# Attention block with causal maxima: the batches of maxima two steps earlier, and the maxima scaled where their row is copied

## The chip, the cores and the metric

The kernel runs on one core of a Trainium2 chip. The metric is the device time in microseconds (us) of one execution; lower is better. A core has five engines that run their own instruction queues and meet only at semaphores: TensorE (PE; its weight loads are shown as PEld), VectorE (DVE), ScalarE (ACT), GpSimd (POOL) and SyncE (SP, which only issues DMAs here).

## The reference, cut to what matters

```python
x = L0_attn_x                                   # [1, 2048, 128]
latent_kv = x @ w_kv_down                       # rank 128
k, v = split(latent_kv @ w_kv_up)               # 16 heads of 64
q = x @ w_q
att = softmax(causal(q k^T * 64 ** -0.5))       # per head, over the keys
x = layernorm(x + (att @ v) @ w_out)
x = layernorm(x + mixture_of_experts(x))        # 8 experts, top 2, hidden 256
```

The softmax subtracts the maximum of each row of scores. The change touches how and when the kernel finds these maxima. The experts and the two layer norms come after the part that is spoken of here.

## The kernel before

All 2048 x 2048 causal scores of a head are made twice: once roughly, to find the maximum of each row, and once exactly, transposed, for the exponential. f32 operands are split into a high and a low 16-bit part, and products are sums of matmuls of such parts.

**Units and steps.** A head is cut into 36 units of up to 512 columns of scores (`UNITS`; `NU` = 36), in four chunks of 512 queries (units 0 to 2, 3 to 9, 10 to 20, 21 to 35). Two heads make a pair of 72 steps, and eight pairs follow one another in a loop of seven iterations, with the first steps ahead of it and the last pair written out behind it. Steps 0 to 35 of a pair score its first head (head 0), steps 36 to 71 its second (head 1). In step n TensorE issues, in this order: the score of unit n+1 (L586 to L589), the first group of other work of the step, the high part of the context matmuls of unit n-1 (`pv_hi`, L605 and L606), a second group of work, the low part of the context matmuls of unit n-2 (`pv_lo`, L616), and any further groups. ScalarE takes the exponential of a unit (L840). The residue of the exponential (exact value less its 16-bit part, `prob_rest`) is made by VectorE (L1036) or by GpSimd (L1287); `LO_ON_POOL` shares the units out: up to step `FIRST_MAX` of a head 30% go to GpSimd, from there on all. Three steps after a chunk's last unit VectorE takes the reciprocal of its sums (L1041) and normalises it into `heads_out` (L1048). That frees one of the two accumulator banks, for which the second chunk after it waits.

**Other work** is laid out by step in `pair_work`, for the second head in the first 36 steps and for the next pair's first head in the last 36:
- `max`: ten batches of four rough score tiles (L539), one every `APART` = 3 steps from `FIRST_MAX` on. VectorE reduces each tile, diagonal ones by a masked custom operation with an accumulator read (L1005), others plainly (L1008). Batches 0, 2, 5 and 9 are diagonal and have widths 128, 256, 512 and 384 in this order.
- after batches 2 and 9 (`EARLY - 1` and the last) VectorE reduces half of the rows' maxima (`row_max`, L1027) and scales them to `neg_max` in f16 (L1029), with a wait on `max_step` between the two.
- `row` (steps `ROW_AT`): TensorE transposes half of the maxima (L546), VectorE copies the row to `max_rows` (L1018), and ScalarE's queue sends it by DMA into the score operands (L849), two steps later for the first half, one step later for the second (`ROW_COPY`). That DMA is issued ahead of ScalarE's next exponential.
- `v` (`V_AT`), `qk` (`QK_AT`, the next pair's) and `turn` (`TURNS`, transposes of finished heads, L551) are "split" items: TensorE computes into a work bank, ScalarE copies out the high part (L830), then VectorE the low part (L956), which frees the bank.

**Banks and order.** The four work banks go round: item number k uses bank k mod 4, and TensorE waits until the item four before it has freed the bank (L500 and L501). VectorE takes items in the order that `defer` makes: a split item is held back and put behind the first item of the next row that has one, or alone in the next row where that is empty.

```python
def defer(steps):
    for row in steps:
        mine, before = [], held
        for item in row:
            if not split: mine.append(item)
            if held: mine.append(held)
            held = item if split else None
        if held and held is before:
            mine.append(held); held = None
```

**DMAs.** When all scores of a head are done (and the projections of the next q and k are out), SyncE lays out the next operands for the maxima (three DMAs, L413 to L415), and after the second row has landed those for the scores (L420 to L422). Behind the second half of the second head's v, ScalarE's queue loads the next pair's weights `w_cur` (L833), for which the next first q waits (L519).

Of the kernel before, what the change touches and what calls it, by code (L numbers as in the profile page):

```python
# [17 lines left out]
F16 = mybir.dt.float16  # L18
# [5 lines left out]
P = 128  # L24
# [53 lines left out]

FIRST_MAX, APART = 9, 3
ROW_AT = (20, 40)
ROW_COPY = 2, 1
V_AT = (6, 7)
QK_AT = (13, 16, 19, 22, 25, 28, 31, 34)
TURNS = (13, 19, 31, 41)


LO_ON_POOL, _due = [], 0
# [160 lines left out]
def block_kernel(nc, x, w_kv_down, w_kv_up, w_q, w_out, W1, b1, W2, b2, Wg, bg, out):  # L250
    with ExitStack() as ctx:
# [37 lines left out]
        mask_qk = sb("mask_qk", [P, CH], BF16)  # L289
        part_max = sb("part_max", [P, NT, NCH])  # L290
        row_max = sb("row_max", [P, NT])
        neg_max = sb("neg_max", [P, NT], F16)
        max_rows = sb("max_rows", [NT // 2, P], F16)
        recip = sb("recip", [P, 2, TPC])

# [188 lines left out]
        def _(pe):  # L484
# [11 lines left out]
            def do_work(whole, item, p):  # L496

                w, dst = item.work, work_bank[item.bank]
                kind = w[0]
                if item.turn > 0:  # L500
                    pe.wait_ge(work_free[item.bank], whole[item.bank] + item.turn)  # L501
                if kind == "x":
                    pe.wait_ge(in_x[w[1]], DMA)
                    if w[1] == 0:
                        pe.wait_ge(consts, 5)
                    for j in range(TPC):
                        last = nc.tensor.transpose(dst[:, j * P:(j + 1) * P], x_sb[:, w[1] * TPC + j, :], ident[:, :])
                elif kind == "latent":
                    if w[1] == 0:
                        pe.wait_ge(split_w, 1)  # L510
                    chunk_of("x", w[1])
                    cols = slice(w[1] * CH, (w[1] + 1) * CH)
                    last = mm3(dst[:, :], wd[:, 0, :], wd[:, 1, :], xT[:, 0, cols], xT[:, 1, cols])
                elif kind == "qk":
                    if p is None:
                        pe.wait_ge(split_w, 2)
                        chunk_of("x" if w[1] == "q" else "latent", w[2])
                    elif w[1:] == ("q", 0):
                        pe.wait_ge(w_loaded, base(pe, p, DMA))  # L519
                    s, src = (0, xT) if w[1] == "q" else (2, latT)  # L520
                    cols = slice(w[2] * CH, (w[2] + 1) * CH)
                    last = mm3(dst[:, :], w_cur[:, s, :], w_cur[:, s + 1, :], src[:, 0, cols], src[:, 1, cols])
                elif kind == "v":
                    cols = slice(w[1] * HD, (w[1] + 1) * HD)
                    for i in range(NT // 2):
                        toks = slice((w[2] * NT // 2 + i) * P, (w[2] * NT // 2 + i + 1) * P)
                        last = mm3(dst[:, i * HD:(i + 1) * HD], latT[:, 0, toks], latT[:, 1, toks],
                                   w_cur[:, 4, cols], w_cur[:, 5, cols])
                elif kind == "max":
                    _, h, t, g, i = w[:5]  # L530

                    if is_first(w) and i in (0, EARLY):
                        pe.wait_ge(for_max[0] if i else for_max_early, FOR_MAX)
                    elif i == 0:
                        pe.wait_ge(for_max[h], (p + 1) * FOR_MAX)
                    n = min(CH, (t + 1) * P - g * CH)
                    r = slice(HD, P) if i % 2 else slice(0, HD)
                    keys = ops[h][:, KA, :] if i % 2 == 0 else k_twin_first if is_first(w) else k_twin[h]
                    last = nc.tensor.matmul(dst[:, 0:n], ops[h][r, QA, t * P:(t + 1) * P], keys[r, g * CH:g * CH + n],  # L539
                                            start=True, stop=True)  # L540
                elif kind == "row":

                    _, h, half = w[:3]
                    pe.wait_ge(max_step, 8 * (p or 0) + 4 * h + 2 * half + 2)
                    tiles = slice(half * NT // 2, (half + 1) * NT // 2)
                    last = nc.tensor.transpose(dst[0:NT // 2, 0:P // 2].bitcast(F16), neg_max[:, tiles], ident16[:, :])  # L546
                elif kind == "turn":

                    pe.wait_ge(normed, (p * ACCS if isinstance(p, int) else base(pe, p, ACCS)) + (NCH + w[1] + 1))
                    for j in range(TPC):  # L550
                        last = nc.tensor.transpose(dst[:, j * P:(j + 1) * P], heads_out[:, w[1] * TPC + j, :], ident[:, :])  # L551
                elif kind == "experts":
                    if w[1] == 0:
                        pe.wait_ge(expert_in, 2 * DMA)
                    for j in range(TPC):
                        i = w[1] * TPC + j
                        src = w1_raw[:, i, :] if i < BLOCKS else w2_raw[:, i - BLOCKS, :]
                        last = nc.tensor.transpose(dst[:, j * P:(j + 1) * P], src, ident[:, :])
                elif kind == "gate":
                    pe.wait_ge(in_small, 4 * DMA)  # L560
                    last = nc.tensor.transpose(dst[:, 0:EXPERTS + BLOCKS], small_raw[:, :],
                                               ident[0:EXPERTS + BLOCKS, 0:EXPERTS + BLOCKS])
                last.then_inc(work_done, 1)
# [216 lines left out]
        def _(act):  # L780
# [98 lines left out]

            act.wait_ge(in_small, 4 * DMA)  # L880
            act.wait_ge(scores, PAIRS * UB)
            act.wait_ge(max_step, PAIRS * 8)
            nc.scalar.activation(b2_split[:, 0, :], b2_sb[:, :], ACT.Copy, scale=WS).then_inc(b2_hi, 1)

            def root(c):
# [60 lines left out]
        def _(dve):  # L946
# [21 lines left out]
            def do_work(s, k, whole, item, p):  # L968
# [20 lines left out]
                elif kind == "turn":  # L989
                    cols = bass.ds(p * T + w[1] * CH, CH)  # L990
                    ins = lo_part(oT[:, 1, cols], src[:, :], 1.0, oT[:, 0, cols])
                elif kind == "experts":
                    i = w[1] * TPC * P
                    t, i = (w1T, i) if i < BLOCKS * P else (w2T, i - BLOCKS * P)
                    ins = lo_part(t[:, 1, i:i + CH], src[:, :], WS, t[:, 0, i:i + CH])
                elif kind == "gate":
                    nc.vector.tensor_copy(b1T[:, :], src[:, EXPERTS:EXPERTS + BLOCKS])
                    ins = lo_part(wgT[:, 1, :], src[:, 0:EXPERTS], WS, wgT[:, 0, :])
                elif kind == "max":
                    _, h, t, g, i = w[:5]  # L1000
                    n = min(CH, (t + 1) * P - g * CH)
                    if g == t // TPC:
                        if is_first(w) and i == 0:
                            dve.wait_ge(consts, 5)
                        ins = nc.vector.tensor_tensor_reduce(src[:, 0:n], src[:, 0:n], mask_qk[:, CH - n:CH], 1.0, NEG, ALU.add, ALU.max,  # L1005
                                                             accum_out=part_max[:, t, g:g + 1])
                    else:
                        ins = nc.vector.tensor_reduce(part_max[:, t, g:g + 1], src[:, 0:n], AX.X, ALU.max)  # L1008
                elif kind == "row":

                    _, h, half = w[:3]
                    if half == 1:
                        dve.wait_ge(row_in[h], base(dve, p, 2 * DMA) + DMA)
                    elif h == 1:
                        dve.wait_ge(row_in[0], base(dve, p, 2 * DMA) + 2 * DMA)
                    else:
                        wait(dve, row_in[1], base(dve, p, 2 * DMA))
                    ins = nc.vector.tensor_copy(max_rows[:, :], src[0:NT // 2, 0:P // 2].bitcast(F16))  # L1018
                ins.then_inc(work_free[item.bank], 1)
                if kind == "max" and w[4] in (EARLY - 1, len(MAXES) - 1):  # L1020

                    half = int(w[4] >= EARLY)
                    tiles = slice(half * NT // 2, (half + 1) * NT // 2)
                    done = base(dve, p, 8) + (4 * w[1] + 2 * half)
                    for b in range(WORK_BANKS):
                        dve.wait_ge(work_free[b], whole[b] + item.maxima[b])
                    nc.vector.tensor_reduce(row_max[:, tiles], part_max[:, tiles, :], AX.X, ALU.max).then_inc(max_step, 1)  # L1027
                    dve.wait_ge(max_step, done + 1)
                    nc.vector.tensor_scalar(neg_max[:, tiles], row_max[:, tiles], -1.0 / MS, SHIFT / MS, ALU.mult, ALU.add) \  # L1029
                        .then_inc(max_step, 1)  # L1030

            def prob_rest(n, u):
                width = unit(n)[3]
# [301 lines left out]
```

## Time and profile before

| | |
|---|---|
| median of 3 runs | 840.65 us (839.56 to 843.1) |
| profiled execution | 840.13 us, span of its trace 838.3 us |
| TensorE busy | 788.0 us (94%), mean granted clock 0.974 |
| VectorE, GpSimd, ScalarE busy | 672.0, 535.6, 464.8 us |
| a pair in the loop | 82.0 us: 43.5 us for the first head, 38.5 for the second |

Times are read as follows. Lines are named L and their number. Matmuls overlap: the next starts long before the one before it has ended, so the cost of a matmul on TensorE is the distance from its start to the next start, not its duration; the busy shares of TensorE say little of how well it is filled. In square brackets behind an instruction stands how long its engine was idle before it and what released it.

### The profile page before, as it was taken

To read this page: it belongs to the slowest core of one execution; us is meant where nothing else is said; L and a number is where in the kernel's file an instruction comes from. 1 tells how busy PE (TensorE), PEld (TensorE's weight loads), DVE (VectorE), ACT (ScalarE), POOL (GpSimd) and SP (SyncE) were. 2 spreads that over 40 slices of the span, in tenths; PEclk is the share of its full clock that TensorE was granted. 3 is DMA by queue.
4 is the path that set the end of the run, shared out by engine and by line. 5 is a ranking of instruction groups with operands and counts; after the bars stand their busy time and mean duration, and the time that the engine had idled before them with its cause. 6 is when DMAs were issued, how large, how long until landed. Compare 5 with 4: busy or idle time off the path is not lost. (4 is left out here: it accounts for less than half of the span.)

```text
span 838.3 us, 28088 instructions
## 1 busy us (share of the span) xinstructions
PE 788.0 (94%) x11373; PEld 511.6 (61%) x11373; DVE 672.0 (80%) x1684; ACT 464.8 (55%) x809; POOL 535.6 (64%) x536
## 2 busy tenths in 40 slices
PE   6799999999999999999999999999999999889994
PEld 2245666566656665666566656566666678767773
DVE  3988888888888888888888888888888824766678
ACT  4336655666566566656656666566556582224442
POOL 5638595859585858595768676867778692113331
PEclk9769999999999999999999999999999999969998
DMA  4520404040404040403041304221323200000001
GB/s 139 130 58 2 84 9 99 2 89 2 99 2 90 2 99 3 89 17 84 2 90 35 66 5 87 52 50 21 71 52 89 79 3 2 2 1 1 0 1 51
DMA packets 18778, 38.96 MB, mean 46 GB/s; under 512 B 2704, under 2 KB 10288, under 8 KB 18544
## 3 DMA queue, kind: packets, MB, share of 16 engines
q1 hardware_dynamic: 16608, 35.68, 19.1%
q8 instruction: 86, 1.41, 0.7%
q10 hardware_dynamic: 2064, 1.70, 0.6%
q14 instruction: 20, 0.16, 0.1%
HBM read 5.53 MB, written 1.05 MB: 8 GB/s over the span
## 5 line engine op out<-in xcount | busy, mean ns | idle before, releaser
L1287 POOL TENSOR_TENSOR prob_lo<-prob 128x512 f16<-128x512 f32 (+1 forms) x480 | 474.2, 1010 | 181.2 <-ACT prob L840 178.2
L840 ACT ACTIVATE prob<-bank 128x512 f32<-128x512 f32 (+1 forms) x576 | 328.2, 573 | 258.5 <-PE bank L589 234.6
L1008 DVE TENSOR_REDUCE part_max<-bank 128x1 f32<-128x512 f32 x384 | 238.2, 682 | 42.9 <-PE bank L539 41.5
L605 PE MATMUL bank<-v_ext,prob 128*128 128x65 f16 x2176 | 213.6, 194 | 13.6 <-DVE heads_out L1048 13.6
L586 PE MATMUL bank<-ops 128*128 128x512 f16 (+3 forms) x640 | 223.1, 349 | 0.4 <-ACT prob L840 0.4
L605 PEld LDWEIGHTS bank<-v_ext,prob 128*128 128x128 bf16 x2176 | 166.9, 99 | 92.4 <-issue 34.1
L589 PE MATMUL bank<-ops 96*128 96x512 f16 (+3 forms) x640 | 221.6, 351 | 0.0
L606 PE MATMUL bank<-v_ext,prob 128*128 128x64 f16 x2176 | 212.3, 195 | 0.0
L606 PEld LDWEIGHTS bank<-v_ext,prob 128*128 128x128 bf16 x2176 | 157.3, 98 | 34.3 <-issue 0.3
L616 PE MATMUL bank<-v_ext,prob_lo 128*128 128x65 f16 x2176 | 159.8, 194 | 0.9 <-POOL prob_lo L1287 0.8
L1005 DVE CUSTOM_DVE_ANT_0 bank<-bank,mask_qk 128x128 f32<-128x128 f32 (+3 forms) x256 | 117.7, 521 | 6.2 <-PE bank L539 4.7
L616 PEld LDWEIGHTS bank<-v_ext,prob_lo 128*128 128x128 f16 x2176 | 105.6, 98 | 1.3 <-POOL prob_lo L1287 1.3
L1307 POOL TENSOR_TENSOR prob_lo<-prob 128x512 f16<-128x512 f32 x32 | 34.4, 1076 | 95.0 <-ACT prob L907 95.0
L539 PE MATMUL bank<-ops 64*128 64x512 f16 (+1 forms) x320 | 90.2, 358 | 2.6 <-DVE part_max L1008 1.8
L1036 DVE TENSOR_TENSOR prob_lo<-prob 128x512 f16<-128x512 f32 x96 | 69.5, 725 | 6.0 <-ACT prob L840 6.0
L589 PEld LDWEIGHTS bank<-ops 96*128 96x128 f16 x640 | 62.2, 97 | 12.9 <-issue 0.4
L907 ACT ACTIVATE prob<-bank,b1T 128x512 f32<-128x512 f32 x64 | 40.9, 684 | 43.5 <-PE bank L489 43.5
L586 PEld LDWEIGHTS bank<-ops 128*128 128x128 f16 x640 | 63.2, 99 | 1.7 <-ACT prob L840 1.4
L539 PEld LDWEIGHTS bank<-ops 64*128 64x128 f16 x320 | 19.4, 94 | 62.1 <-issue 53.0
L588 PE MATMUL bank<-ident,mask_qk 128*128 128x128 f16 x256 | 56.2, 219 | 0.0
L956 DVE SCALAR_TENSOR_TENSOR pair_qk<-bank,pair_qk 128x512 f16<-128x512 f32 x64 | 43.5, 682 | 8.5 <-ACT pair_qk L830 8.2
L1201 DVE SCALAR_TENSOR_TENSOR ops<-bank,w_all,ops 128x128 f32 (+1 forms) x128 | 36.0, 343 | 16.4 <-PE bank L489 16.3
(162 smaller groups left out, 1249.7 us busy)
## 6 DMA issues: line engine op xcount, KB each, us to landing
ops<-pair_qk SPq DMA_DIRECT2D x62, 256.0 KB, 4.4
ops<-pair_qk SPq DMA_DIRECT2D x15, 512.0 KB, 4.6
w2T<-pair_qk SPq DMA_DIRECT2D x8, 256.0 KB, 5.6
w1T<-pair_qk SPq DMA_DIRECT2D x7, 256.0 KB, 5.8
w_cur<-w_all ACTq DMA_DIRECT2D x7, 192.0 KB, 4.7
x_sb<-in_L_attn_x_dram SPq DMA_DIRECT2D x4, 256.0 KB, 4.5
oT<-in_L_attn_w_kv_up_dram SPq DMA_DIRECT2D x1, 1024.0 KB, 8.4
ops<-pair_qk SPq DMA_DIRECT2D x8, 128.0 KB, 2.9
```

Of the source, the lines that this page charges most:

```text
L539: last = nc.tensor.matmul(dst[:, 0:n], ops[h][r, QA, t * P:(t + 1) * P], keys[r, g * CH:g * CH + n], start=True, stop=True)
L586: nc.tensor.matmul(part, ops[h][:, KA, keys], ops[h][:, QA, qs], start=True, stop=False)
L588: nc.tensor.matmul(part[:, 0:P], mask_qk[:, CH - P:CH], ident16[:, :], start=False, stop=False)
L589: last = nc.tensor.matmul(part, ops[h][0:KB, KBS, keys], ops[h][0:KB, QB, qs], start=False, stop=True)
L605: nc.tensor.matmul(acc, lhs, v_ext[h][:, kb, 0:VW], start=fresh, stop=False, skip_group_check=True)
L606: nc.tensor.matmul(acc[:, 0:HD], lhs, v_ext[h][:, kb, VW:VX], start=False, stop=False, skip_group_check=True)
L616: last = nc.tensor.matmul(acc_of(c)[:, j, :], prob_lo[:, n % RING, at + (j - j0) * P:at + (j - j0 + 1) * P], v_ext[h][:, kb, 0:VW], start= ...
L840: nc.scalar.activation(prob[:, n % RING, 0:width], score_bank[n % 2][:, 0:width], ACT.Exp).then_inc(exps, 1)
L1005: ins = nc.vector.tensor_tensor_reduce(src[:, 0:n], src[:, 0:n], mask_qk[:, CH - n:CH], 1.0, NEG, ALU.add, ALU.max, accum_out=part_max[:, ...
L1008: ins = nc.vector.tensor_reduce(part_max[:, t, g:g + 1], src[:, 0:n], AX.X, ALU.max)
L1036: nc.vector.tensor_tensor(prob_lo[:, n % RING, 0:width], src, hi_of(src), ALU.subtract).then_inc(lo_dve, 1)
L1287: nc.gpsimd.tensor_tensor(prob_lo[:, n % RING, 0:width], src, hi_of(src), ALU.subtract).then_inc(lo_pool, 1)
```

## The change

`FIRST_MAX` goes from 9 to 7: the batches of a head stand in steps 7, 10, ... 34 and not 9, 12, ... 36, and GpSimd takes all residues from step 7 on (62 units of 72, where it took 60). The rows move from 20 and 40 to 18 and 39, the second half of v from 7 to 8, q and k from 13, 16, ... 34 to 12, 14, 17, ... 32, three of the four turns two steps forward. The scaling to `neg_max` is taken out: TensorE transposes `row_max` in f32, and the copy of the row out of the bank scales and rounds it to f16. The rise of `max_step` per half is one, not two.

```diff
--- before.py
+++ after.py
@@ -78,12 +78,12 @@
 
 
 
-FIRST_MAX, APART = 9, 3
-ROW_AT = (20, 40)
+FIRST_MAX, APART = 7, 3
+ROW_AT = (18, 39)
 ROW_COPY = 2, 1
-V_AT = (6, 7)
-QK_AT = (13, 16, 19, 22, 25, 28, 31, 34)
-TURNS = (13, 19, 31, 41)
+V_AT = (6, 8)
+QK_AT = (12, 14, 17, 20, 23, 26, 29, 32)
+TURNS = (11, 17, 29, 41)
 
 
 LO_ON_POOL, _due = [], 0
@@ -289,7 +289,6 @@
         mask_qk = sb("mask_qk", [P, CH], BF16)
         part_max = sb("part_max", [P, NT, NCH])
         row_max = sb("row_max", [P, NT])
-        neg_max = sb("neg_max", [P, NT], F16)
         max_rows = sb("max_rows", [NT // 2, P], F16)
         recip = sb("recip", [P, 2, TPC])
 
@@ -541,9 +540,9 @@
                 elif kind == "row":
 
                     _, h, half = w[:3]
-                    pe.wait_ge(max_step, 8 * (p or 0) + 4 * h + 2 * half + 2)
+                    pe.wait_ge(max_step, 4 * (p or 0) + 2 * h + half + 1)
                     tiles = slice(half * NT // 2, (half + 1) * NT // 2)
-                    last = nc.tensor.transpose(dst[0:NT // 2, 0:P // 2].bitcast(F16), neg_max[:, tiles], ident16[:, :])
+                    last = nc.tensor.transpose(dst[0:NT // 2, 0:P], row_max[:, tiles], ident[:, :])
                 elif kind == "turn":
 
                     pe.wait_ge(normed, (p * ACCS if isinstance(p, int) else base(pe, p, ACCS)) + (NCH + w[1] + 1))
@@ -879,7 +878,7 @@
 
             act.wait_ge(in_small, 4 * DMA)
             act.wait_ge(scores, PAIRS * UB)
-            act.wait_ge(max_step, PAIRS * 8)
+            act.wait_ge(max_step, PAIRS * 4)
             nc.scalar.activation(b2_split[:, 0, :], b2_sb[:, :], ACT.Copy, scale=WS).then_inc(b2_hi, 1)
 
             def root(c):
@@ -1015,19 +1014,15 @@
                         dve.wait_ge(row_in[0], base(dve, p, 2 * DMA) + 2 * DMA)
                     else:
                         wait(dve, row_in[1], base(dve, p, 2 * DMA))
-                    ins = nc.vector.tensor_copy(max_rows[:, :], src[0:NT // 2, 0:P // 2].bitcast(F16))
+                    ins = nc.vector.tensor_scalar(max_rows[:, :], src[0:NT // 2, 0:P], -1.0 / MS, SHIFT / MS, ALU.mult, ALU.add)
                 ins.then_inc(work_free[item.bank], 1)
                 if kind == "max" and w[4] in (EARLY - 1, len(MAXES) - 1):
 
                     half = int(w[4] >= EARLY)
                     tiles = slice(half * NT // 2, (half + 1) * NT // 2)
-                    done = base(dve, p, 8) + (4 * w[1] + 2 * half)
                     for b in range(WORK_BANKS):
                         dve.wait_ge(work_free[b], whole[b] + item.maxima[b])
                     nc.vector.tensor_reduce(row_max[:, tiles], part_max[:, tiles, :], AX.X, ALU.max).then_inc(max_step, 1)
-                    dve.wait_ge(max_step, done + 1)
-                    nc.vector.tensor_scalar(neg_max[:, tiles], row_max[:, tiles], -1.0 / MS, SHIFT / MS, ALU.mult, ALU.add) \
-                        .then_inc(max_step, 1)
 
             def prob_rest(n, u):
                 width = unit(n)[3]
```

## Rows read from the trace of the kernel before

**Rows 1.** Stretches of one pair's two heads: us, then busy us by engine, clock, DMA.
```profile
293.38:336.89 43.51, 42.08 (x628) 25.89 (x625) 37.27 (x88) 26.90 (x47) 30.38 (x31) 1.00 0.22 49
336.89:375.40 38.51, 37.71 (x612) 24.57 (x609) 33.09 (x82) 23.13 (x41) 28.86 (x31) 1.00 0.24 50
```

**Rows 2.** Waits of TensorE, whole span: total us, times, longest.
```profile
PE bank L605 <- DVE heads_out L1048: 13.6, 15, 1.5
...
PE bank L546 <- DVE neg_max L1029: 3.5, 7, 0.5
```

**Rows 3.** Timeline of TensorE at a pair's start: start us, us, instruction.
```profile
297.95 0.22 PE L546 MATMUL bank<-ident,neg_max 128*8 128x128 f16 x1 [0.50 <-DVE neg_max L1029]
299.09 0.19 PE L605 MATMUL bank<-v_ext,prob 128*128 128x65 f16 x1 [0.93 <-DVE heads_out L1048]
```

**Rows 4.** Timeline of TensorE at a first-half row, step 20.
```profile
318.27 0.22 PE L546 MATMUL bank<-ident,neg_max 128*8 128x128 f16 x1
318.42 0.20 PE L605 MATMUL bank<-v_ext,prob 128*128 128x65 f16 x1
```

**Rows 5.** Timeline of VectorE at that pair's start.
```profile
296.90 0.90 DVE L1029 TENSOR_SCALAR neg_max<-row_max 128x8 f16<-128x8 f32 x1
297.71 0.68 DVE L1036 TENSOR_TENSOR prob_lo<-prob 128x512 f16<-128x512 f32 x1
...
298.52 0.42 DVE L1048 TENSOR_TENSOR heads_out<-bank,recip 128x256 f32<-128x256 f32 x1
```

**Rows 6.** Timeline of TensorE at a second head's start, step 40.
```profile
340.89 0.22 PE L546 MATMUL bank<-ident,neg_max 128*8 128x128 f16 x1
341.91 0.19 PE L605 MATMUL bank<-v_ext,prob 128*128 128x65 f16 x1 [0.80 <-DVE heads_out L1048]
```

**Rows 7.** Timeline of TensorE, batch 2 behind a turn: its first and fourth matmul.
```profile
353.67 0.23 PE L539 MATMUL bank<-ops 64*128 64x128 f16 x1
...
354.07 0.33 PE L539 MATMUL bank<-w1T,ops 64*128 64x384 f16 x1
```

**Rows 8.** Timeline of TensorE, batch 9: its first and fourth matmul.
```profile
293.80 0.23 PE L539 MATMUL bank<-ops 64*128 64x128 f16 x1
...
293.92 0.32 PE L539 MATMUL bank<-w1T,ops 64*128 64x384 f16 x1
```

**Rows 9.** Timeline of GpSimd in the last half pair.
```profile
671.04 26.31 POOL L1287 TENSOR_TENSOR prob_lo<-prob 128x512 f16<-128x512 f32 x27 [1.02 <-ACT prob L840]
```

**Rows 10.** All instructions of the scaling, L1029: min/median/max ns.
```profile
L1029 DVE TENSOR_SCALAR neg_max<-row_max x32: 171/622/902, 33.0 to 663.3; 128x8 f16<-128x8 f32 x32
```

**Rows 11.** Timeline of GpSimd at that pair's start.
```profile
296.73 1.04 POOL L1287 TENSOR_TENSOR prob_lo<-prob 128x512 f16<-128x512 f32 x1 [1.48 <-ACT prob L840]
```

**Rows 12.** Groups by line and shape: count, busy us, mean ns, idle before.
```profile
L956 DVE SCALAR_TENSOR_TENSOR pair_qk<-bank,pair_qk 128x512 f16<-128x512 f32 x64 | 43.5, 682 | 8.5 <-ACT pair_qk L830 8.2
...
L551 PE MATMUL bank<-ident,heads_out 128*128 128x128 f32 x128 | 19.3, 273 | 0.8 <-DVE heads_out L1048 0.8
```

**Rows 13.** Timeline of TensorE, batch 0 in step 9: its first matmul.
```profile
305.07 0.23 PE L539 MATMUL bank<-ops 64*128 64x128 f16 x1
```

**Rows 14.** Timeline of VectorE, the same batch: its first maximum and accumulator read.
```profile
305.33 0.30 DVE L1005 CUSTOM_DVE_ANT_0 bank<-bank,mask_qk 128x128 f32<-128x128 f32 x1
305.55 0.14 DVE L1005 DVE_READ_ACCUMULATOR2_ANT part_max<- 128x1 f32 x1
```

**Rows 15.** Timeline of VectorE ahead of rows 7: the turn's low part.
```profile
353.33 0.68 DVE L956 SCALAR_TENSOR_TENSOR oT<-bank,oT 128x512 f16<-128x512 f32 x1
```

**Rows 16.** Timeline of ScalarE's queue: the load of the next weights.
```profile
303.54 0.57 ACTq L833 DMA_DIRECT2D w_cur<-w_all  x1
```

**Rows 17.** Timeline of TensorE: the first q from these weights.
```profile
309.30 0.38 PE L487 MATMUL bank<-xT,w_cur 128*128 128x512 f16 x1
```

**Rows 18.** All loads of these weights, L833: time to landing.
```profile
DMA to landing us min/median/max: 2.3/4.7/5.6
```

**Rows 19.** Timeline of SyncE's queue: last layout for the maxima.
```profile
293.82 1.85 SPq L415 DMA_DIRECT2D w2T<-pair_qk  x1
```

**Rows 20.** DMA issues by line: KB each, median us to landing.
```profile
w2T<-pair_qk SPq DMA_DIRECT2D x8, 256.0 KB, 5.6
```

## The prediction

> **What bounds the kernel now.** I read the stretches first, then the waits, then the timelines of three places. In the stretches of one pair (its two heads last 43.51 and 38.51 us, and the next pair repeats both to 0.02 us) TensorE is busy 42.08 and 37.71 us at full granted clock, VectorE 37.27 and 33.09, GpSimd 30.38 and 28.86 [rows 1]. So the loop is TensorE's instruction order, and only what TensorE waits for counts. The matmuls overlap, so I measure from start to start. The view of waits names two large ones: the first context matmul (L605) on `heads_out` (VectorE's normalisation, which frees an accumulator bank), 13.6 us in 15 waits, and the row of maxima (L546) on `neg_max`, 3.5 us in 7 [rows 2]. The reader should see that 15 is 7 + 8: once at the start of each later pair, once at the start of each second head.
>
> **The change, part by part.**
>
> *Stalls that go.* At a pair's start TensorE sits idle 0.50 us before the row and its next matmul comes 1.14 us later, at 299.09 [rows 3]; at a row that waits for nothing that second step is 0.15 [rows 4]. So this place costs 0.50 + 0.99 = 1.49 us. VectorE shows why: the last batch of maxima is in step 36 or 72, where the score units are narrow and steps short; behind it `neg_max` runs 0.90 us and the normalisation ends only at 298.94 [rows 5]. At the second head the same place costs 1.02 - 0.15 = 0.87 us [rows 6].
>
> The change puts that batch two steps earlier (34 and 70) and takes `neg_max` out. What is late next there? In the new order VectorE has at the head's start only the residues of units 37 and 38 (0 and 2 at a pair's start; 0.68 us for a wide one [rows 5]), the reciprocal and the normalisation. I count from the end of the last low context matmul of the old head: two more steps plus the next score, some 2.1 us, before TensorE needs the accumulator. The reciprocal and normalisation take 0.6 us, so both waits should go whole. The row copy then follows on VectorE in step 39, and ScalarE, whose queue holds the next exponential behind that copy's DMA, is late by some 0.4 us, one step before TensorE asks for it. I take 0 for that. A batch two steps after a turn (the third batch of the second head) also has its fourth matmul 0.40 us after its first [rows 7] where 0.12 is natural [rows 8]; the new order leaves between none and all of this 0.28, I take half, 0.14.
>
> Per loop iteration: 1.49 + 0.87 + 0.14 = 2.50 us, times 7 = 17.5. The last pair adds 0.87 at its second head, though that half is bound by GpSimd afterwards (27 residues without a gap, 26.31 us [rows 9]); the new shares start this run two units earlier and give it 0.5 us. Set-up loses two short scalings, 0.3 (171 ns each at the least [rows 10]). Sum of gains 19.2 us, between 16.5 (0.28 and the last half give nothing) and 21.5.
>
> *The scaled copy.* `neg_max` takes 171 to 902 ns, 622 in the middle [rows 10], and its 0.90 us at 296.90 lie across a GpSimd instruction of 1.04 us from 296.73 [rows 5, 11]. The Trainium skill, VectorE: DVE Perf Modes, section "Why PSUM operands drop a tier", says that the mode which uses both SBUF read ports is closed to an operand in PSUM; the GPSIMD Engine Reference, section "Key points", says that those interfaces are shared with VectorE in such modes. By these the new copy, which reads PSUM, would cost about the 0.21 us of the old copy and not 0.9; no run here shows it yet, and since TensorE waits for neither, the sum is the same either way. The copy has one visible customer, ScalarE's row DMA; between 0.2 and 0.9 us it only moves the 0.4 us above.
>
> *The row in f32.* 32 transposes read f32 instead of f16: a turn's f32 transpose takes 273 ns [rows 12], the f16 row 219 (0.22 in [rows 3]). That is 0.05 us more each, 0.11 if the weight load doubles as well. About 30 lie in TensorE-bound stretches: 1.5 to 3.3 us, I take 2.1, nearer to the measured 0.05.
>
> *New bank waits, the largest term.* Four work banks are handed out in rotation, so the fourth matmul of a batch needs the bank of the item just ahead of the batch. If that item is a projection (kind "v" or "qk"), the bank is free only after ScalarE's copy and then VectorE's low part. Before, at least one empty step stands between every such item and a batch. After it, three do not have one: v of the second head, first half, in step 6 and the batch in 7; the first q in 12 and the batch in 13; v of the first head in 42 and the batch in 43. And `defer` puts the low part of an item behind the *first item of the next row*. In VectorE's order it thus becomes: batch's first maximum, low part, second maximum. TensorE, in order, has issued three matmuls and stands at the fourth, with the context matmuls queued behind it.
>
> The price from rows: the first maximum starts on VectorE 0.26 us after its matmul [rows 13, 14]; what follows it starts 0.22 us later [rows 14]; a low part lasts 0.68 us [rows 12]; and TensorE's fourth matmul starts 0.06 us after a low part's end (353.33 + 0.68 = 354.01, then 354.07 [rows 7, 15]). Sum 1.22 us after the batch's first matmul, where 0.12 is natural [rows 8]: 1.10 us lost. All three batches are diagonal ones with these widths. ScalarE's high part is done before that and sets nothing. The bounds: 1.0 if the pieces overlap a little more, 1.28 if the low part starts only behind the maximum's accumulator read (0.14 us) and a little. Count: 8 (every pair) + 7 + 7 = 22. Cost 24.2 us, 22.0 to 28.2. Nothing hides it: every other engine is idle or ahead at these places, and GpSimd's lead is no use to TensorE.
>
> *Moved DMAs.* The weights of the next pair are loaded from ScalarE's queue behind the second half of v, now in step 8, not 7, for the first q in step 12, not 13. Before: issued 303.54, wanted 309.30 [rows 16, 17], 5.8 us for a median of 4.7, between 2.3 and 5.6 [rows 18]. After: the work between v's end and q is one pv, two plain steps, one batch and a score, about 3.4 us from the issue. The slow landings share the engines with SyncE's three score layouts; in the new order the bank wait in step 7 and the earlier row leave those mostly done. So 0 to 1.2 us in 7 places, 0 to 8 us; I take 0. SyncE's layout for the maxima: last piece issued at 293.82 [rows 19], 5.6 us to land [rows 20], needed by the first batch at 305.07 [rows 13]; 5.7 us of slack lose two steps (2.4) and the vanished stall (1.5), so 1.8 remain: cost 0. The two residues that go from VectorE to GpSimd (steps 8 and 44) lie where GpSimd has gaps: 0.
>
> **The rivals.**
> 1. *The weight load comes late*: TensorE waits up to 1.2 us at the first q in each of 7 loops, 847 + 8 = 855. For it: 4.7 us median against 3.4. Against: the load starts later than the layouts that slowed it.
> 2. *The bank wait is cheap, and the kernel is not slower*: the low part is done ahead of the batch's first maximum, so that it follows ScalarE at once. It then ends some 0.75 us after the fourth matmul's natural start, because ScalarE's high part ends only about when the batch begins; 22 x 0.35 = 7.7 us less, 839.6. It decides at 0.9 us a wait: below that the gains pay for it. Against: the order that `defer` writes out.
> 3. *The heads' starts keep half of their waits*, because the row copy or a residue of VectorE stands before the normalisation: 8.8 us of gain gone, 856. Against: 0.6 us of work with 2.1 us for it, and the row itself waits for nothing where its batch lies far enough back [rows 4].
>
> **How the numbers follow.** Costs 24.2 + 2.1, gains 19.2: +7.1 us. The profiled execution took 840.13 us (span 838.3 and 1.8 around it), the median of the runs is 840.65; the forecast is 847.3. With all bounds at one end it is 842.1 and 855.2. I give this case 0.78, of which 0.60 lie above +0.5% (844.9; half a per cent is about what a measurement of this kernel can tell from no change) and 0.18 within it; rival 1 has 0.07 (slower), rival 2 0.05 (within), rival 3 0.05 (slower), and 0.05 is for gains that I don't see (faster). So slower 0.72, within 0.5% 0.23, faster 0.05. The range 840 to 853.5 leaves out the far ends of the dear rivals and the unseen gain.
>
> **What would show each step.** Right: L605's wait on `heads_out` and L546's on a maximum almost gone from the view of waits; new waits of L539 on `v_ext` and `pair_qk` (L956), about 1.1 us each, 15 and 7 times; heads of some 44.3 and 38.7 us by stretches. Wrong: L539's fourth matmul 0.1 us after the first in steps 7, 13 and 43; a wait of L487 on the `w_cur` DMA (rival 1); `heads_out` still in the list (rival 3).

## The result, and the profile after

| | before | after |
|---|---|---|
| median of 15 runs each | 840.79 us (839.52 to 843.3) | 847.65 us (843.68 to 851.43) |
| ratio after to before, 95% interval | | 1.0083 [1.0066, 1.01] |
| profiled execution | 840.13 us, span 838.3 | 850.43 us, span 848.6 |
| mean granted TensorE clock in it | 0.974 | 0.967 |

The changed kernel is 0.8% slower. The total lies where the forecast put it (847.3), but two of the terms behind it were wrong in opposite directions, and one effect was not in the sum at all. The lines of the code are one lower than before: L538 is the rough score, L545 the row, L604 the first context matmul, L955 the low part, L1004 the masked maximum, L1017 the copy of the row, L1031 VectorE's residue, L1043 the normalisation.

The view of TensorE's waits of the changed kernel (total us, times, longest) answers to [rows 2]:

```profile
PE bank L538 <- DVE v_ext L955: 17.2, 17, 1.5
PE bank L538 <- DVE pair_qk L955: 5.5, 7, 0.8
```

The two waits of before, on `heads_out` and on `neg_max`, have left the head of the list: the one on `heads_out` remains once, with 0.8 us, at the second head of the last pair, where the prediction had booked 0.87 of gain. In their place stand the bank waits that the prediction counted: 15 on v (the other two of the 17, 0.43 and 0.31 us, are in the set-up) and 7 on q. But 0.8 is the longest for q, and 1.5 the longest for v. That difference is the first error.

The stretches of heads (us, busy us by engine, granted clock, share of DMA) answer to [rows 1]. First come a first head, the second head behind it, and the next first head, then a piece out of that last one:

```profile
129.99:174.28 44.29, 42.06 (x628) 26.20 (x625) 36.32 (x85) 26.89 (x48) 30.98 (x32) 1.00 0.22 48
174.28:212.77 38.49, 37.68 (x612) 24.93 (x609) 31.92 (x79) 23.23 (x42) 30.50 (x32) 1.00 0.24 50
212.77:258.62 45.85, 43.62 (x628) 27.33 (x625) 36.33 (x85) 26.89 (x47) 31.00 (x32) 0.96 0.21 46
223.00:226.40 3.40, 3.40 (x50) 2.72 (x48) 0.96 (x3) 1.68 (x3) 1.04 (x1) 0.51 0.48 128
```

A first head now takes 44.29 us (43.51 before), a second head 38.49 (38.51). Some first heads take 45.85: in these the row of the last stretch is found, 3.4 us at about half of the clock (the level of 1.2 GHz), 1.3 us behind an idle stretch of TensorE. It occurs in three of the eight pairs, and nowhere in the loop of the kernel before.

TensorE's timeline (start us, us, instruction, idle before it and its releaser), with the first and fourth matmul of the batches in steps 7 and 13; [rows 8] show them where nothing is waited for:

```profile
304.21 0.23 PE L538 MATMUL bank<-ops 64*128 64x128 f16 x1
...
306.10 0.33 PE L538 MATMUL bank<-w2T,ops 64*128 64x384 f16 x1 [1.45 <-DVE v_ext L955]
...
313.22 0.23 PE L538 MATMUL bank<-ops 64*128 64x128 f16 x1
...
314.44 0.33 PE L538 MATMUL bank<-w2T,ops 64*128 64x384 f16 x1 [0.78 <-DVE pair_qk L955]
```

In step 13 the fourth matmul starts 1.22 us after the first, 1.10 more than the natural 0.12, as worked out. In step 7 it is 1.89 us: 1.77 lost, in seven pairs; the first pair has 1.10 there too. VectorE's timeline of step 7 shows what came first there:

```profile
303.93 1.30 DVE L1031 TENSOR_TENSOR prob_lo<-prob 128x512 f16<-128x512 f32 x1
305.15 0.28 DVE L1004 CUSTOM_DVE_ANT_0 bank<-bank,mask_qk 128x128 f32<-128x128 f32 x1
...
305.36 0.68 DVE L955 SCALAR_TENSOR_TENSOR v_ext<-bank,v_ext 128x512 f16<-128x512 f32 x1
```

The order maximum, low part is the predicted one, and so is its pace (0.21 us from one to the other, then 0.68). But the maximum starts 0.94 us after its matmul and not 0.26, for VectorE is at the residue of unit 6, which takes 1.30 us here against 0.68 in [rows 5]. GpSimd's timeline has the neighbour, the residues of the next units, as the new shares give them to it from step 7 on:

```profile
303.64 2.06 POOL L1282 TENSOR_TENSOR prob_lo<-prob 128x512 f16<-128x512 f32 x2 [2.60 <-ACT prob L839]
```

In step 43, where the wait is 1.10, a residue of VectorE (unit 42) also stands just ahead of the batch (first matmul at 265.49), and GpSimd's next one runs beside it:

```profile
264.68 0.68 DVE L1031 TENSOR_TENSOR prob_lo<-prob 128x512 f16<-128x512 f32 x1
...
264.92 1.91 POOL L1282 TENSOR_TENSOR prob_lo<-prob 128x512 f16<-128x512 f32 x2 [2.35 <-ACT prob L839]
```

There VectorE starts 0.24 us ahead of GpSimd and takes its 0.68 us; in step 7 it starts 0.29 us behind GpSimd and takes 1.30. So the order of the two starts makes the difference, not that both run. The changed kernel's trace bears this out throughout: all 29 of VectorE's 512-wide residues that start while one of GpSimd's is running end 0.55 to 0.68 us after GpSimd's. By the timeline VectorE is late in step 7 because of the low part of a turn, at 302.99 for 0.69 us; the second heads have no turn there, nor has the first pair, whose step 7 has 1.10.

The rows of maxima are the second error. TensorE's weight loads (PEld) and matmuls at a row in f32, changed kernel:

```profile
299.60 0.09 PEld L545 LDWEIGHTS bank<-ident,row_max 128*8 128x8 f32 x1
...
299.59 0.38 PE L588 MATMUL bank<-ops 96*128 96x512 f16 x1
299.81 0.27 PE L545 MATMUL bank<-ident,row_max 128*8 128x128 f32 x1
299.92 0.19 PE L604 MATMUL bank<-v_ext,prob 128*128 128x65 f16 x1
```

And those of a row in f16 in the kernel before, whose own matmul is in [rows 4]:

```profile
318.26 0.08 PEld L546 LDWEIGHTS bank<-ident,neg_max 128*8 128x8 f16 x1 [0.43 <-issue]
...
317.96 0.38 PE L589 MATMUL bank<-ops 96*128 96x512 f16 x1
```

The f32 row's weights are loaded under the score matmul ahead of it, 0.21 us before its own matmul; that starts 0.22 us after the score, which is the score's own pace, and the context matmul follows 0.11 us later. The f16 row's weights were loaded only 0.01 us before its matmul, which starts 0.31 us after the score; the next came 0.15 later. So a row costs TensorE 0.11 us in f32 and 0.31 - 0.22 + 0.15 = 0.24 in f16. The change saves 0.13 us a row, where I had it lose 0.07.

**The sum.** Per loop iteration the new waits cost 1.77 + 1.10 + 1.10 = 3.97 us. The two heads got longer by 44.29 + 38.49 - 82.02 = 0.76. So the gains are 3.2: 2.36 for the two heads' starts, 0.52 for four rows, and 0.3 for the rest. Of that rest 0.2 is the batch behind a turn, whose fourth matmul now comes 0.19 us after the first, where [rows 7] have 0.40:

```profile
273.63 0.23 PE L538 MATMUL bank<-ops 64*128 64x128 f16 x1
...
273.82 0.33 PE L538 MATMUL bank<-w1T,ops 64*128 64x384 f16 x1
```

Beside this stand the half-clock stretches: each of the first heads that holds one takes 1.56 us more.

### The profile page after: what moved, and what is told of

Read it like the earlier page. It is cut to its first block, busy times and chain, and to the rows that moved or that the text cites. A ratio compares the mean times of both kernels' runs of the same rounds, so it can differ in the third digit from the quotient of the medians.

```text
span 848.6 us, 28070 instructions
## 1 busy us (share of the span) xinstructions
PE 792.9 (93%) x11373; PEld 520.6 (61%) x11373; DVE 655.3 (77%) x1636; ACT 465.6 (55%) x809; POOL 552.6 (65%) x552
## 4 chain that ended last, share of the span: by engine, by line
PE 79%; DVE 11%; ACT 2%; POOL 2%; issue 2%; ACTq 1%; DVEq 0%; POOLq 0%
PE bank L585 13%; PE bank L588 13%; PE bank L604 9%; PE bank L538 9%; PE bank L605 7%; PE bank L615 7%; PE bank L486 6%; PE bank L487 6%; PE bank L488 6%; DVE prob_lo L1031 2%; POOL prob_lo L1282 2%; PE bank L587 2%; DVE part_max L1007 1%; PE bank L550 1%; ACT prob L839 1%
## 5 line engine op out<-in xcount | busy, mean ns | idle before, releaser
L1282 POOL TENSOR_TENSOR prob_lo<-prob 128x512 f16<-128x512 f32 (+1 forms) x496 | 491.2, 1009 | 173.3 <-ACT prob L839 169.4
L604 PEld LDWEIGHTS bank<-v_ext,prob 128*128 128x128 bf16 x2176 | 169.0, 99 | 84.5 <-issue 50.6
L604 PE MATMUL bank<-v_ext,prob 128*128 128x65 f16 x2176 | 214.1, 194 | 0.8 <-DVE heads_out L1043 0.8
L1004 DVE CUSTOM_DVE_ANT_0 bank<-bank,mask_qk 128x128 f32<-128x128 f32 (+3 forms) x256 | 118.6, 517 | 17.1 <-PE bank L538 17.1
L538 PE MATMUL bank<-ops 64*128 64x512 f16 (+1 forms) x320 | 90.5, 359 | 2.5 <-DVE part_max L1007 1.7
L1031 DVE TENSOR_TENSOR prob_lo<-prob 128x512 f16<-128x512 f32 x80 | 67.0, 838 | 11.0 <-ACT prob L839 9.6
L538 PE MATMUL bank<-w2T,ops 64*128 64x512 f16 (+2 forms) x160 | 45.6, 350 | 16.4 <-DVE v_ext L955 11.0
L538 PEld LDWEIGHTS bank<-ops 64*128 64x128 f16 x320 | 19.5, 94 | 60.1 <-issue 48.6
L955 DVE SCALAR_TENSOR_TENSOR pair_qk<-bank,pair_qk 128x512 f16<-128x512 f32 x64 | 43.9, 688 | 9.5 <-ACT pair_qk L829 9.4
```

Source lines behind the costliest of these rows:

```text
L604: nc.tensor.matmul(acc, lhs, v_ext[h][:, kb, 0:VW], start=fresh, stop=False, skip_group_check=True)
L1031: nc.vector.tensor_tensor(prob_lo[:, n % RING, 0:width], src, hi_of(src), ALU.subtract).then_inc(lo_dve, 1)
L1282: nc.gpsimd.tensor_tensor(prob_lo[:, n % RING, 0:width], src, hi_of(src), ALU.subtract).then_inc(lo_pool, 1)
```

## The experiments

Each kernel is compared with the kernel before on the same chip; the changed kernel stands at 1.0083.

**1. The new steps, with the old maxima and rows.** The kernel before with these constants alone:

```diff
-FIRST_MAX, APART = 9, 3
-ROW_AT = (20, 40)
+FIRST_MAX, APART = 7, 3
+ROW_AT = (18, 39)
-V_AT = (6, 7)
-QK_AT = (13, 16, 19, 22, 25, 28, 31, 34)
-TURNS = (13, 19, 31, 41)
+V_AT = (6, 8)
+QK_AT = (12, 14, 17, 20, 23, 26, 29, 32)
+TURNS = (11, 17, 29, 41)
```

> Only the schedule of the change (steps of batches, rows, v, q and k, turns); the scaling and its wait stay, and the row is transposed in f16. Theory: the waits on the normalisation at the heads' starts go because the last batch is earlier, with or without the scaling, and the bank waits stay; the f16 row costs 0.13 us more than the f32 row in some 30 places (0.24 against 0.11 from start to start). So about 4 us above the changed kernel's 847.65: 850 to 853. Rival, the waits went because the scaling went: TensorE's wait on heads_out comes back by at least half (over 6 us in the view of waits), and the time is 856 or more.

Measured: 851.69 us, ratio 1.0115 [1.0096, 1.0134]. Its waits of TensorE, and the stretches of a first and a second head:

```profile
PE bank L539 <- DVE v_ext L956: 17.2, 17, 1.5
...
PE bank L539 <- DVE pair_qk L956: 5.5, 7, 0.8
```

```profile
132.75:177.45 44.70, 42.47 (x628) 26.03 (x625) 36.92 (x87) 27.01 (x48) 30.55 (x32) 1.00 0.21 48
177.45:216.03 38.58, 37.80 (x612) 24.70 (x609) 32.36 (x81) 23.26 (x41) 30.51 (x32) 1.00 0.24 50
```

The new waits come from the steps alone, to the digit, and the wait on `heads_out` is gone here too: the relief at the heads' starts is the schedule's, not the copy's. What the scaled copy and the f32 row add to it is 44.70 + 38.58 - 82.78 = 0.50 us per iteration, four rows at 0.13.

**2. The scaled copy and the f32 row, with the old steps.** The changed kernel with the six old values of experiment 1.

> Only the scaled copy and the f32 row; every step as before the change. Theory: no bank wait is added; 0.50 us before the row goes at 7 pair starts, as do some 0.3 to 0.9 us of the wait on the normalisation there, and the f32 row saves 0.13 us in some 30 places: 840.8 - 3.5 - 4 - 4 = 829, between 827 and 833. Rival, the f32 row is dearer as the prediction had it (2.1 us more): 834 to 837.

Measured: 839.01 us, ratio 0.9977 [0.9965, 0.9988]. The gain is there but small, 1.8 us where some 12 were expected, and both the theory and its rival missed. Its heads, its waits, then VectorE at a pair's start and the GpSimd instruction beside it:

```profile
128.45:171.85 43.40, 41.94 (x628) 25.96 (x625) 36.91 (x86) 26.90 (x47) 30.38 (x31) 1.00 0.22 49
171.85:210.16 38.31, 37.67 (x612) 24.66 (x610) 32.35 (x80) 23.05 (x41) 28.71 (x31) 1.00 0.24 50
```

```profile
PE bank L604 <- DVE heads_out L1043: 12.4, 9, 1.5
...
PE bank L604 <- ACT prob L839: 3.8, 6, 0.6
```

```profile
295.27 1.53 DVE L1031 TENSOR_TENSOR prob_lo<-prob 128x512 f16<-128x512 f32 x1
...
296.93 0.42 DVE L1043 TENSOR_TENSOR heads_out<-bank,recip 128x256 f32<-128x256 f32 x1
...
295.21 1.04 POOL L1282 TENSOR_TENSOR prob_lo<-prob 128x512 f16<-128x512 f32 x1 [1.48 <-ACT prob L839]
```

`neg_max` is out, and the residue behind it has moved up into its place, into the same 1.04 us of GpSimd. It starts 0.06 us behind GpSimd's and takes 1.53 us instead of 0.68, so it takes back 0.85 of the 0.9 us of `neg_max`: from the start of the residue to that of the normalisation it is 1.66 us, where [rows 5] have 1.62 from the start of `neg_max`. The row itself no longer waits, and the context matmul behind it waits for 1.46 us in its stead. What I had expected, that the wait shrinks by the length of `neg_max`, took the residue's length for fixed. At the second heads the wait on the normalisation gave way in six cases to one on the exponential. The saving per iteration is 0.3 us. The f32 row costs its 0.11 us at the old steps too: at step 20, where nothing waits for it, 0.22 us from the score to the row and 0.11 to the next, so its price goes with the type and not with the place.

**3. The low part of a held item ahead of a batch's first maximum.** The changed kernel, one line in `defer`:

```diff
+            ahead = held and item.work[0] == "max"
+            if ahead:
+                mine.append(held)
             if not split:
                 mine.append(item)
-            if held:
+            if held and not ahead:
                 mine.append(held)
```

> The changed kernel, but VectorE takes a held low part ahead of the next batch's first maximum, not behind it. Theory: the waits of a batch's fourth matmul shrink to what ScalarE's high part and the low part need: 1.10 to about 0.7 us for the first q and the first head's v, 1.77 to about 1.6 where the residue of unit 6 comes first: 14 x 0.4 + 8 x 0.15 = 7 us less, 840 to 843. Rival, the place in VectorE's order is not what sets the wait: 847, waits as long as they were.

Measured: 838.22 us, ratio 0.9971 [0.9958, 0.9984], below the 840 to 843 expected. Its waits:

```profile
PE bank L541 <- DVE v_ext L958: 12.7, 17, 1.3
...
PE bank L541 <- DVE pair_qk L958: 2.7, 7, 0.4
```

Together these fall by 7.3 us, from 22.7 to 15.4, and the median by 9.4; the profile of this run has no half-clock stretch in the loop, which may be the rest. The idle time at the first q falls to a half, 0.4 us: from start to start it loses 0.70 us and not 1.10, near the 0.75 of the prediction's rival 2; the one in step 7 stays long, for the residue of unit 6 precedes the low part in either order. So rival 2 was a true mechanism, and what decided against it was the order that `defer` writes, as the prediction said.

**4. No projection in the step before a batch.**

```diff
-V_AT = (6, 8)
-QK_AT = (12, 14, 17, 20, 23, 26, 29, 32)
-TURNS = (11, 17, 29, 41)
+V_AT = (8, 11)
+QK_AT = (14, 17, 20, 23, 26, 29, 32, 35)
+TURNS = (14, 17, 29, 41)
```

> The changed kernel with the items moved off the steps ahead of a batch: v in steps 8 and 11, q and k in 14, 17, ... 35, the first turn in 14. Batches, rows and the scaled copy stay as changed. Theory: all 22 bank waits go (8 x 1.77 + 14 x 1.10 = 29.6 us) and with the longest of them the stretches at half clock (3 to 5 us): 847.65 - 33 = 814, between 811 and 820. Rival, the loss of the change is in the moved batches themselves or in the loads of weights: 835 or more.

Measured: 854.05 us, ratio 1.0149 [1.0126, 1.0173], the slowest of all, where the fastest was expected. Its waits, its stretches (a first head, a second head, and a piece out of a later second head), and SyncE's last layout for the maxima with the matmul that needs it:

```profile
PE bank L538 <- DMA w1T<-pair_qk: 21.5, 7, 3.6
```

```profile
130.91:172.40 41.49, 41.06 (x619) 25.78 (x616) 35.69 (x84) 26.32 (x47) 31.07 (x32) 1.00 0.22 50
254.24:297.44 43.20, 39.56 (x616) 26.40 (x615) 32.30 (x80) 23.82 (x42) 30.54 (x32) 0.96 0.22 45
347.50:354.30 6.80, 4.85 (x60) 3.75 (x61) 2.25 (x9) 1.20 (x2) 1.31 (x2) 0.50 0.57 118
```

```profile
257.64 2.13 SPq L414 DMA_DIRECT2D w1T<-pair_qk  x1
...
264.74 0.21 PE L538 MATMUL bank<-ops 64*128 64x128 f16 x1 [3.62 <-DMA w1T<-pair_qk]
```

The bank waits have vanished, and a first head is down to 41.49 us, so the cause is right. What I overlooked is SyncE: moving the last k from step 32 to 35 moves the layout of the next operands, which waits for its low part, behind the start of the next head. It is issued at 257.64, 3.4 us after that start, and the first batch stands for 2.4 to 3.6 us in seven heads. In five of the seven a stretch at 1.2 GHz begins within the gap or up to 1.2 us behind it; the row shown has the longest length, 6.8 us, and begins within its gap.

**5. The residue of unit 6 to GpSimd.** The changed kernel and one line:

```diff
+LO_ON_POOL[6] = True
```

> The changed kernel with the residue of unit 6 of the first head made by GpSimd, not VectorE. In the changed kernel that residue takes 1.30 us on VectorE beside GpSimd's residue of unit 7 and stands ahead of the batch in step 7, whose wait is 1.77 us where the two others are 1.10. Theory: this wait falls to about 1.1 us in all 8 pairs (5.4 us), and the stretches at half clock, which came after waits of 1.8 us in 3 of 8 pairs, go with it (3 x 1.6): 847.65 - 5.4 - 4.8 = 837.5, between 836 and 842. Rival, ScalarE's high part of v sets that wait: 847, and half-clock stretches stay.

Measured: 841.94 us, ratio 1.0005 [0.9991, 1.0018], at the upper end of the range. A first head, and the waits on v:

```profile
130.93:174.54 43.61, 42.05 (x628) 26.17 (x625) 35.22 (x84) 26.89 (x47) 31.71 (x33) 1.00 0.22 48
```

```profile
PE bank L539 <- DVE v_ext L956: 12.5, 17, 0.8
```

With VectorE free ahead of the batch, the longest wait on v falls from 1.5 to 0.8 us, the length of those in step 13: 7 x 0.67 = 4.7 us (17.2 to 12.5), and the head is shorter by as much (44.29 to 43.61). So it is the residue that made up the difference between 1.77 and 1.10. The profile of this run has no half-clock stretch in the loop. The 4.8 us expected for these was the profiled run's; the median run of the changed kernel has fewer of them, as is worked out below.

**6. The first q one step earlier**, in step 11 and not 12, so that an empty step lies between it and the batch in 13:

```diff
-QK_AT = (12, 14, 17, 20, 23, 26, 29, 32)
+QK_AT = (11, 14, 17, 20, 23, 26, 29, 32)
```

> The changed kernel with the first q in step 11, not 12, so that an empty step stands between it and the batch in step 13. Theory: its seven bank waits of 1.10 us go: 847.65 - 7.7 = 840, between 837 and 843. Rival, the load of the weights, issued behind v in step 8, is not there some 2.6 us later: TensorE waits 0.3 to 1 us on that DMA in each of the 7 loops and half or more of the gain is lost, 844 or more.

Measured: 840.06 us, ratio 0.9986 [0.9972, 1.0001]. A first head:

```profile
128.49:171.66 43.17, 41.72 (x628) 26.09 (x625) 36.26 (x85) 26.91 (x48) 31.02 (x32) 1.00 0.22 49
```

The wait on q is gone and the head is shorter by 44.29 - 43.17 = 1.12 us, its price of 1.10. TensorE waits for the weights only once in the whole run, 0.7 us, though they are wanted a step earlier still. Their load in the changed kernel, L832 (KB, median us to landing):

```profile
w_cur<-w_all ACTq DMA_DIRECT2D x7, 192.0 KB, 2.3
```

It lands in 2.3 us and not in the 4.7 of [rows 18], in its new place behind SyncE's layouts: this is against rival 1. The waits on v are unchanged in this run (17.2 us, longest 1.5), yet its profile has no half-clock stretch. So the gap in step 7 does not always bring one.

**7. Experiment 4 with the projections of q and k in time.** Two of them in step 14, so that the last stands in 32 again:

```diff
-QK_AT = (14, 17, 20, 23, 26, 29, 32, 35)
+QK_AT = (14, 14, 17, 20, 23, 26, 29, 32)
```

> The run with nothing ahead of a batch again, but the last k back in step 32 (two q in step 14, then 17, 20, 23, 26, 29, 32). In that run the bank waits were gone, but the last k in step 35 held SyncE's layout for the next maxima back, and TensorE waited 3.1 us for it in each of 7 second heads, with half-clock stretches after that. Theory: without both, first heads of 41.5 us, second heads of 37.4 us: 7 x (82.0 - 78.9) = 21.7 us less than before the change and some 2 at the ends: 817, between 814 and 821. Rival, another load (weights for q in step 14, 3 us behind v in step 11) takes the place: 825 or more.

Measured: 824.88 us, ratio 0.9796 [0.9777, 0.9816]. A first and a second head, and the largest wait that is new in the loop:

```profile
128.97:171.10 42.13, 41.70 (x628) 26.24 (x625) 36.37 (x85) 26.88 (x47) 31.07 (x32) 1.00 0.23 50
171.10:208.64 37.54, 37.36 (x612) 24.82 (x610) 32.08 (x79) 23.23 (x42) 30.56 (x32) 1.00 0.25 51
```

```profile
PE bank L486 <- DVE part_max L1004: 3.1, 7, 0.5
```

The layouts are in time, and the heads have lost 2.16 and 0.95 us against the changed kernel. It came out 8 us above the 817 expected, 4 above the range. Some 4 of the 8 are one wait that is left, which experiment 8 takes away: v in step 8 waits for a bank of the batch in step 7, again because the residue of unit 6 (1.29 us, begun behind GpSimd's) delays that batch on VectorE. The rest stays open.

**8. Experiment 7 with `LO_ON_POOL[6] = True`.**

> The run with nothing ahead of a batch and the last k in step 32, and the residue of unit 6 made by GpSimd as well. Without the second edit TensorE still waited 0.6 us in step 8 of each first head, for a work bank whose maximum on VectorE stood behind that residue (1.29 us beside GpSimd's). Theory: this wait goes in 8 pairs, 0.5 to 0.6 us each, and first heads take 41.5 us, not 42.1: 824.9 - 4.5 = 820.4, between 818.5 and 822. Rival, GpSimd then has four wide residues in a row from unit 6 on and TensorE waits for one of them (L616 on prob_lo) instead: 824 or more.

Measured: 820.47 us (816.78 to 822.29), ratio 0.974 [0.9717, 0.9764]. The same two heads:

```profile
128.07:169.61 41.54, 41.54 (x628) 26.24 (x625) 35.17 (x84) 26.88 (x48) 31.68 (x33) 1.00 0.23 51
169.61:207.01 37.40, 37.35 (x612) 24.81 (x609) 32.05 (x79) 23.25 (x42) 30.55 (x32) 1.00 0.25 51
```

The median falls by the 4.4 us expected. TensorE is now busy through the whole first head. With the waits of the starts and the bank waits gone, this version beats both kernels, by 2.6 and some 3.4%. The idea of the change was sound; the steps chosen for v and the first q, and the share of one residue, ate it.

## Why the prediction came out as it did

- **The stalls that go: right.** L604's wait on `heads_out` and the row's wait on the maxima left the list, and experiment 1 shows it for the steps alone. The batch behind a turn was given half of its 0.28 us and gained 0.21. The 0.87 us booked for the last pair's second head did not come.
- **The scaled copy: right, and more sharply than the trace of before could say.** All 32, with the length in ns (least, median, most):

```profile
L1017 DVE TENSOR_SCALAR max_rows<-bank x32: 268/269/280, 34.4 to 674.2; 8x128 f16<-8x128 f32 x32
```

  Against 171 to 902 in [rows 10], 12 ns of spread: 31 of the 32 lie whole within a GpSimd instruction, so with its operand in PSUM it is not slowed by GpSimd. `neg_max` was: alone it took 0.17 us, and the 23 that began within one of GpSimd's residues in the kernel before took 0.59 to 0.90 and ended 0.03 us after it. The length of 0.21 us foreseen was 0.06 short. The trace agrees with what the prediction took from the Trainium skill, VectorE: DVE Perf Modes, section "Why PSUM operands drop a tier".
- **The f32 row: the sign failed.** "I take 2.1" of cost came from durations (273 ns against 219), though the prediction itself says that the cost of a matmul is the distance between starts. By starts it is 0.11 us against 0.24, a gain of 0.13 each, some 4 us for 30 rows; the error of this step is 6.1 us. [Rows 4] held a part of it: the step behind the row, 0.15. The part ahead of it, 0.31 where the score's own pace is 0.22, was left out.
- **The bank waits: place, cause and count right, the size right in 15 of 22.** 1.10 us in steps 13 and 43 and in the first pair's step 7. In the other seven pairs step 7 loses 1.77, which adds 7 x 0.67 = 4.7 us. The sentence that failed is "every other engine is idle or ahead at these places". VectorE is not: unit 6 is the last of the head that the new shares leave to it, and begun behind GpSimd's its residue takes 1.30 us. The price was taken from a batch in step 9 of the kernel before, where this residue (1.18 us there, at 302.53) had ended 1.4 us ahead of the batch. Experiment 5 shows this by taking the residue away. The Trainium skill, GPSIMD Engine Reference, section "Key points", names VectorE instructions with two SBUF inputs beside those in the two-port modes as ones that contend with GpSimd. The prediction applied it to `neg_max` alone; the residue has two such inputs, and the trace agrees (0.68 us alone, 1.30 and 1.53 where GpSimd's began first; 0.68 also where VectorE's did).
- **The moved DMAs: 0 was right**, by experiment 6 and the landing of 2.3 us. The layouts did not come late in the changed kernel, but landed only 0.25 to 1.6 us ahead of the first batch, where the prediction had 1.8 left; moved by three steps, as in experiment 4, they come late.
- **The rivals.** Rival 1 is refuted by the changed kernel's waits, which have none on `w_cur`'s load, and by experiment 6. Rival 2's mechanism works if the order is changed (experiment 3), which this change did not do. Its break-even of 0.9 us a wait left out the 2.1 us of the rows; with them it is (19.2 - 2.1) / 22 = 0.78. Rival 3 is refuted by the waits. The one on the residue, a slowed VectorE instruction ahead of a batch, was not among them.
- **Not in the sum: the clock.** Three stretches of 3.4 us at 1.2 GHz make three of the first heads some 1.56 us longer in the profile, 4.7 us. The runs differ in this: the fastest of the changed kernel, 843.68 us, had a mean granted clock of 0.977, the three slowest, 850.43 to 851.43, had 0.967, and one such stretch lowers the mean by 0.002. What decides whether a gap brings one is not shown.

So the sum for the profiled run would have been 847.3 - 6.1 + 4.7 + 4.7 = 850.6, and it took 850.43. But the profiled run has a fourth half-clock stretch behind the last pair, where the kernel before has none so early; it is worth up to 1.7 us and not in the sum:

```profile
707.75:711.10 3.35, 3.35 (x35) 3.35 (x33) 0.88 (x2) 1.76 (x3) 0.00 (x0) 0.50 0.00 0
```

From the last pair to the end the changed kernel takes 145.1 us and the one before 143.0, so the terms are looser, by some 2 us, than the sum makes them look. The median run, 847.65 us, had a mean clock of 0.973, which at 0.002 for each is three stretches fewer than those four, or about one: 847.3 - 6.1 + 4.7 + 1.6 = 847.5, an estimate. That the median was met was therefore luck: the f32 rows, 6 us too dear, stood against the waits in step 7 and the clock.

## What to carry to other kernels

Price a wait together with the queue of the engine that ends it, at the very step where it will stand: here the same wait cost 1.77 us in one step and 1.10 in another, because one residue ahead of it began behind GpSimd's and the other ahead of it. An instruction taken out of a contended spot gives back only what the next one doesn't lose there. Where a small matmul changes its type, read the distance between starts on both sides of it, and when a projection is moved, follow what its completion releases on every queue.

## What the runs showed of the hardware that was not expected

- An f16 transpose with 8 stationary columns between full matmuls cost 0.24 us of TensorE, the same transpose in f32 0.11. The f32 one's weights were loaded 0.21 us ahead of it, under the score matmul, the f16 one's 0.01 us ahead. Why the f16 load came so late, the runs don't show.
- A residue on VectorE (two operands in SBUF) takes 0.68 us alone and also where GpSimd's residue starts 0.24 us after it. Where GpSimd's began first and still runs, it ends 0.55 us or more after GpSimd's: 1.30 us long in step 7, 1.53 in experiment 2, whose starts are 0.06 us apart.
- Idle stretches of TensorE of 1.45 us in step 7 were followed by 3.4 us at 1.2 GHz in three pairs of seven in the changed kernel's profile, in one in experiment 1, and in none in experiment 6, with the same waits. In experiment 4, with idle stretches of 2.4 to 3.6 us, five of seven have one, of 3.4 or 6.8 us.
